# A per-channel filter on TensorE: products that stream 32 columns where 8 are wanted

## The chip, the cores and the metric

The kernel runs on one core of a Trainium2 chip. The metric is the device time of one execution in microseconds (us). A core has five engines that matter here: TensorE (PE, matrix products; its weight loads are listed apart as PEld), VectorE (DVE), ScalarE (ACT), GpSimd (POOL) and SyncE (SP, which issues the DMAs). Each works through its own instructions in program order and waits for others through semaphores. The profile also gives the clock that TensorE was granted: 1.00 is 2.4 GHz and 0.50 is 1.2 GHz.

## What is computed

The program is two layers over x of 128 sequences x 64 tokens x 128 channels: an attention to a context, a quantised gated FFN, then a second attention with a state-space filter (below), and a small mixture of experts on the first 256 tokens. Of the reference, the part around the change is this, with most of the layer left out:

```python
def s4d(x, log_dt, A_re, A_im, C_re, C_im, D_skip):
    ...
    K = 2.0 * jnp.einsum('dn,dnl->dl', dC, powers).real
    n = 2 * L
    Kf = jnp.fft.rfft(K, n=n, axis=-1)
    xf = jnp.fft.rfft(x, n=n, axis=1)
    y = jnp.fft.irfft(xf * Kf.T[None], n=n, axis=1)[:, :L]
    return y + x * D_skip
...
c_t = jnp.einsum('btg,bgd->btd', attn_mean, V)
x = layernorm(x_text, g_norm_in, b_norm_in)
scale_in, shift_in = jnp.split(c_t @ W_film_in + b_film_in, 2, axis=-1)
x = x * (1.0 + mod_gate * scale_in) + mod_gate * shift_in
y = s4d(x, log_dt, A_re, A_im, C_re, C_im, D_skip)
scale_out, shift_out = jnp.split(c_t @ W_film_out + b_film_out, 2, axis=-1)
y = y * (1.0 + mod_gate * scale_out) + mod_gate * shift_out
xt = x_text + y
h = layernorm(xt, g_ffn, b_ffn)
h = jax.nn.gelu(h @ W1 + b1, approximate=False) @ W2 + b2
```

The filter is a causal convolution over the 64 tokens of a sequence, with taps of its own for each of the 128 channels. The kernel does it as one 64x64 Toeplitz matrix per channel.

## The kernel before

All data is float32. TensorE does a float32 product as two instructions, so that the trace holds two records for each product in the code (2048 filter products are 4096 records).

The second attention, `second_attention`, works on 16 quads of 512 tokens (8 sequences each; a tile is 128 tokens, which are two sequences on the two halves of the 128 partitions). Its work is cut into half-quad steps x. In each step every engine runs a `body(x)` whose parts belong to different quads, so that the stages of several quads overlap; the order on each engine is that of `body`, written out without loops. On TensorE a step is: `film_in` (L1536), `film_out` (L1545) or `back` (L1584) on alternate steps, `turn` (L1570), `front` (L1476 to L1481), `scores` (L1498), `mean` (L1510), `hidden` (L1577), `attend` (L1524), and last, on some steps, `filter_tokens` (L1562).

`filter_tokens(c, i)` is called for steps 6 and 7, 10 and 11, 14 and 15 and so on: two calls, here called the first piece and the second piece, for each pair of quads c, then two steps without. There are 16 pieces. A piece takes 64 of the 128 channels (k from 0 to 31, in two halves) for 8 tiles; the weights of a product are the Toeplitz matrix `v.tb[r, ch, :]` of one channel for one half of the partitions (64 rows, 64 columns), and the 8 columns that it streams are `xc[r, tiles, ch]`, that channel's tokens of 8 sequences. In `xc` the channels of a tile lie side by side, so that the 8 columns are 512 bytes apart. `half` and `b` choose one of the four 64x64 quarters of the array: the partitions read are those of b, the partitions written those of b or of the other half. The results go to two PSUM banks (`same` and `other`), 8 columns per channel side by side: 32 channels x 8 columns fill columns 0 to 255. A piece is thus 128 products, which is 256 records.

ScalarE's `filtered` (L1702) waits for the piece and copies both banks back into `xc`. Behind that copy in ScalarE's order stand `norm` (L1620) and, as the first thing of the next step, `selection` (L1669), on which POOL's `selected` (L1805), VectorE's `total_of` (L1889) and `inverse` (L1896), POOL's `probs` (L1815) and TensorE's `mean` (L1510) follow one another. VectorE's `out_scale` (L1923) waits for the second piece's copy; `out_shift` (L1931) behind it frees the PSUM bank that `back` (L1584) needs. VectorE's own long work in each step is the selection of the 32 largest scores (L2032, L2034).

TensorE's instructions are read from memory as it goes: the profile shows them as the DMA queue of kind "instruction".

Of the kernel before, what the change touches and what calls it, by code (L numbers as in the profile page):

```python
# [33 lines left out]
D = 128  # L34
# [1231 lines left out]
def half_there(x):  # L1266
    return 0 <= x < HALVES
# [6 lines left out]
def quad_at(x, start):  # L1274

    q = (x - start) // 2
    return q if (x - start) % 2 == 0 and quad_there(q) else None
# [5 lines left out]
def filter_piece(x):  # L1283

    c, i = divmod(x - (2 * CHUNK + 2), 2 * CHUNK)
    return (c, i) if i < 2 and 0 <= c < QUADS // CHUNK else None


def evicted_by_scalar():

    order = Order()
    for x in range(FIRST_STEP, LAST_STEP):
        odd, piece = x % 2, filter_piece(x)
        q = quad_at(x, TURNED)
        if q is not None:
            order.add("turned", q)
        if half_there(x + 2):
            for k in FRONT[odd]:
                order.add(*k, (x + 2) // 2)
        if q is not None:  # L1300
            for c in range(4):
                order.add("hidden", q, c)
        if piece:
            for half in range(2):
                order.add("filter", *piece, half)
    return order


def read_by_vector():

    order = Order()
    for x in range(FIRST_STEP, LAST_STEP):
        if half_there(x - 2):
            order.add("in", x - 2)
        q = quad_at(x, FILM_OUT)
        if q is not None:
            for i in range(2):
                order.add("out", q, i)
        q = quad_at(x, BACK)
        if q is not None:  # L1320
            order.add("back", q)
    return order


def second_attention(nc, a, g):


    v = g.v
# [2 lines left out]
    GONE = -2.0 ** 127  # L1331
    HQ, UT, XC, CT, RE = 6, 4, 4, 3, 3
    RB, DB = 3, 3
    rnum, dnum = evicted_by_scalar(), read_by_vector()
    with ExitStack() as stack:
        m = Memory(nc, stack, "sa")
# [39 lines left out]
        xc = m.sb("xc", (P, XC * QT, D))  # L1376
# [74 lines left out]
        def _(pe):  # L1451

            def slot(*use):
                n = rnum(*use)
                wait(pe, r_used, n - RB + 1)
                return ring[n % RB]
# [92 lines left out]
            def filter_tokens(c, i):  # L1549
                if (c, i) == (0, 0):  # L1550
                    pe.wait_ge(v.t_in, 16 * 2 * (D // v.CHANNELS))
                pe.wait_ge(d_used, dnum("in", 2 * CHUNK * (c + 1) - 1) + 1)
                same, other = slot("filter", c, i, 0), slot("filter", c, i, 1)
                first = QT * (CHUNK * c % XC)
                tiles, n = slice(first, first + CHUNK * QT), CHUNK * QT
                for k in range(D // 4):
                    for half, to in enumerate((same, other)):
                        ch = half * D // 2 + i * D // 4 + k
                        for b in range(2):
                            r = slice(b * SEQ, b * SEQ + SEQ)  # L1560
                            w = slice((b ^ half) * SEQ, (b ^ half) * SEQ + SEQ)
                            last = pe.matmul(to[w, k * n:k * n + n], v.tb[r, ch, :], xc[r, tiles, ch],  # L1562
                                             start=True, stop=True)
                last.then_inc(r_ready, 2)

# [22 lines left out]
            def body(x):  # L1588
                piece = filter_piece(x)
                film_in(x - 2)  # L1590
                q = quad_at(x, FILM_OUT)
                if q is not None:
                    film_out(q)
                q = quad_at(x, BACK)
                if q is not None:
                    back(q)
                turning = quad_at(x, TURNED)
                if turning is not None:
                    turn(turning)
                front(x + 2)  # L1600
                scores(x + 1)
                mean(x - 1)
                if turning is not None:
                    hidden(turning)
                attend(x - 1)
                if piece:
                    filter_tokens(*piece)
# [714 lines left out]
```

## Time and profile before

| | us |
|---|---|
| median of three runs | 1544.22 (1542.84 to 1546.13) |
| the profiled execution | 1543.36 |
| its span, first to last instruction | 1541.6 |
| mean granted TensorE clock over the span | 0.85 |
| second attention, roughly 840 to 1490 us of the span | 650 |
| the experts, behind it | 50 |

In the profile's table of 40 slices each is 38.5 us wide; the second attention is the slices from the 23rd on. A line of the timeline reads: start in us, length in us, engine, line, operation, the tile written and the tiles read, the shape (rows*columns of the weights, then the streamed operand as partitions x columns), the number of records, and in brackets how long the engine was idle before it and who ended that.

### The profile page before, as it was taken

What the parts mean: (1) busy time and instruction counts of PE and PEld (TensorE: products, weight loads), DVE (VectorE), ACT (ScalarE), POOL (GpSimd) and SP (SyncE); (2) the same over time, 40 slices, a digit from 0 to 9 for tenths busy, and PEclk for the clock granted to TensorE, in tenths of its full rate; (3) what the DMA queues carried; (4) which work ended last, traced back from release to release, by engine and by line L of the source; (5) the groups of instructions that cost most, each with busy time, mean ns of one, the idle gap of its engine ahead of it and who ended that gap; (6) DMA issues with size and microseconds to landing.
All of it is one profiled execution on the core that took longest, in us unless ns stands there. A gap on an engine that the chain in (4) does not pass through costs nothing. (4 is left out here: it accounts for less than half of the span.)

```text
span 1541.6 us, 33990 instructions
## 1 busy us (share of the span) xinstructions
PE 1211.2 (79%) x12415; PEld 825.3 (54%) x12415; DVE 1067.7 (69%) x4911; ACT 813.1 (53%) x1499; POOL 467.6 (30%) x672
## 2 busy tenths in 40 slices
PE   1878999999996476656666788898989888888864
PEld 0455666666655232212266456676767666666643
DVE  2487665666668566997964797877786869685235
ACT  1455555555552136875743444566665757564441
POOL 0122232322322100000001443445555545454460
PEclk9999999999997698887978655687888878786887
DMA  8000010000000710000000080100000000000000
GB/s 191 23 16 23 14 26 14 26 14 17 22 14 1 92 18 0 0 0 0 0 0 11 6 121 6 48 7 7 15 14 14 14 15 13 22 8 9 16 21 11
DMA packets 66866, 34.22 MB, mean 22 GB/s; under 512 B 38634, under 2 KB 62644, under 8 KB 66708
## 3 DMA queue, kind: packets, MB, share of 16 engines
q1 hardware_dynamic: 66708, 32.14, 10.4%
q8 instruction: 96, 1.57, 0.4%
q14 instruction: 62, 0.51, 0.1%
HBM read 23.55 MB, written 8.59 MB: 21 GB/s over the span
## 5 line engine op out<-in xcount | busy, mean ns | idle before, releaser
L2034 DVE MATCH_REPLACE8 sa_rest<-sa_m,sa_rest 128x64 f32<-128x64 f32 x768 | 150.3, 208 | 0.0
L833 DVE TENSOR_TENSOR at_sd<-at_s,at_mk 128x512 f32<-128x512 f32 x64 | 44.2, 690 | 134.7 <-PE at_s L683 134.4
L782 POOL TENSOR_TENSOR at_pr<-at_sd,at_sm 128x512 f32<-128x512 f32 x64 | 67.0, 1047 | 190.0 <-DVE at_sm L844 190.0
L2032 DVE MAX8 sa_m<-sa_rest 128x8 f32<-128x64 f32 x768 | 106.0, 210 | 0.4
L1562 PE MATMUL sa_ring<-sa_xc,mix_tb 64*64 64x8 f32 x4096 | 90.0, 224 | 10.3 <-issue 10.3
L1805 POOL TENSOR_TENSOR sa_rest<-sa_so,sa_rest 128x512 f32<-128x512 f32 x32 | 40.6, 1268 | 189.2 <-ACT sa_rest L1669 102.5
L1562 PEld LDWEIGHTS sa_ring<-sa_xc,mix_tb 64*64 64x64 f32 x4096 | 87.6, 176 | 14.4 <-issue 12.6
L751 ACT COPY at_pts<-at_pt 128x512 f32<-128x512 f32 x64 | 37.5, 586 | 103.9 <-PE at_pt L691 103.8
L1584 PE MATMUL sa_d<-g_w,sa_hid 128*128 128x128 f32 x512 | 76.0, 319 | 17.4 <-DVE sa_xq L1931 14.6
L1584 PEld LDWEIGHTS sa_d<-g_w,sa_hid 128*128 128x128 f32 x512 | 73.5, 232 | 25.7 <-issue 20.8
L683 PEld LDWEIGHTS at_s<-at_kt,at_qt 64*64 64x64 f32 x2048 | 66.2, 137 | 37.5 <-ACT at_qt L665 11.4
L1039 PE MATMUL gate_p<-ffn_h_t,g_up_t 128*128 (+1 forms) x96 | 59.0, 765 | 33.3 <-DVE ffn_peak L1091 28.0
L1476 PE MATMUL sa_ring<-sa_ht,g_m 128*96 128x512 f32 x128 | 75.5, 722 | 10.8 <-ACT sa_ht L1637 10.8
L955 POOL PARTITION_ALL_REDUCE ffn_top<-ffn_top x5 | 1.8, 355 | 260.6 <-DVE ffn_top L941 248.9
L1498 PEld LDWEIGHTS sa_s<-sa_ctxt,sa_qm 98*128 98x128 f32 x512 | 66.0, 205 | 27.5 <-ACT sa_ctxt L1639 16.0
L1702 ACT COPY sa_xc<-sa_ring 64x256 f32<-64x256 f32 (+1 forms) x48 | 28.3, 590 | 95.8 <-PE sa_ring L1562 95.2
L1577 PE MATMUL sa_ring<-sa_nt,g_w 128*128 128x512 f32 x128 | 74.5, 729 | 3.5 <-ACT sa_nt L1718 3.5
L1498 PE MATMUL sa_s<-sa_ctxt,sa_qm 98*128 98x64 f32 x512 | 66.9, 288 | 13.0 <-ACT sa_ctxt L1639 13.0
L683 PE MATMUL at_s<-at_kt,at_qt 64*64 64x64 f32 x2048 | 74.8, 224 | 0.0
L1128 PE MATMUL up_p<-ffn_h_t,g_up_t 128*128 (+1 forms) x96 | 47.5, 639 | 32.5 <-PEq L1021 17.3
L714 PE MATMUL at_o<-s_wo,at_ct 128*128 128x128 f32 x512 | 72.0, 287 | 0.8 <-ACT at_ct L757 0.8
L691 PE MATMUL at_pt<-g_ident,at_pr 128*128 128x128 f32 x256 | 44.7, 300 | 32.0 <-POOL at_pr L782 32.0
(310 smaller groups left out, 3182.3 us busy)
## 6 DMA issues: line engine op xcount, KB each, us to landing
at_mk<-mask_rows SPq DMA_DIRECT2D x16, 256.0 KB, 3.8
skewed_taps<-g_taps_sb SPq DMA_DIRECT2D x1, 4096.0 KB, 32.9
mix_tb<-skewed_taps SPq DMA_DIRECT2D x16, 256.0 KB, 6.6
out<-g_x SPq DMA_DIRECT2D x16, 256.0 KB, 2.4
at_ctxn<-in_ctx SPq DMA_DIRECT2D x16, 192.0 KB, 2.6
sa_ctxn<-in_ctx SPq DMA_DIRECT2D x16, 192.0 KB
g_x<-in_x SPq DMA_DIRECT2D x2, 512.0 KB, 6.3
mix_wgu<-in_L_ffn_gate_up_proj SPq DMA_DIRECT2D x1, 1024.0 KB
```

Source lines behind the costliest of these rows:

```text
L683: last = pe.matmul(sp_[t % 2][r, c0:c0 + SEQ], qt[r, u, p, tok], kt[r, u, p, tok], start=True, stop=True)
L714: last = pe.matmul(op[:, t * P:t * P + P], ct[:, t % 2, p, :], s4.wo[:, p, :], start=(p == 0), stop=(p == PAIRS0 - 1))
L782: pool.tensor_tensor(pr[:, t % 2, :, :], sd[:, n % DEEP, :, :], sm[:, n % DEEP, :].unsqueeze(2).to_broadcast([P, 8, SEQ]), ALU.mult).then_ ...
L1039: last = pe.matmul(group[u][:, c, :], g.up_t[:, c * P:c * P + P], f.piece(q), start=True, stop=True)
L1128: last = pe.matmul(group[u][:, c, :], g.up_t[:, c * P:c * P + P], f.piece(q), start=True, stop=True)
L1476: last = pe.matmul(to[0:C, :], g.m1[:, k, :], ht[:, q % 2, :], start=True, stop=True)
L1498: last = pe.matmul(sps[:, c0:c0 + SEQ], qm[:, q % 2, 2 * t + b, p * P:p * P + P], ctxt[:, q % 2, tok], start=True, stop=True)
L1562: last = pe.matmul(to[w, k * n:k * n + n], v.tb[r, ch, :], xc[r, tiles, ch], start=True, stop=True)
L1577: pe.matmul(to[:, :], g.w1[:, c * P:c * P + P], nt[:, :], start=True, stop=True).then_inc(r_ready, 1)
L1584: last = pe.matmul(to[:, t * P:t * P + P], hid[:, c, t * P:t * P + P], g.w2[:, c, :], start=(c == 0), stop=(c == 3))
L2032: last = dve.max(m8[:, par, k, k8, :], src[:, k, :])
L2034: last = dve.match_replace(r[:, k, :], m8[:, par, k, k8, :], src[:, k, :], GONE)
```

## The change

The products of a piece stream the columns of up to four neighbouring channels instead of one, still with the weights of one channel. Only the first 8 columns of a result are wanted. The other 24 land in the columns of the next three channels and are overwritten by the products of those channels, which come later. Towards the end of a piece the number of channels falls to 3, 2 and 1, so that nothing is written beyond column 255.

```diff
     HQ, UT, XC, CT, RE = 6, 4, 4, 3, 3
     RB, DB = 3, 3
+    WIDE = 4
     rnum, dnum = evicted_by_scalar(), read_by_vector()
...
                         for b in range(2):
                             r = slice(b * SEQ, b * SEQ + SEQ)
                             w = slice((b ^ half) * SEQ, (b ^ half) * SEQ + SEQ)
-                            last = pe.matmul(to[w, k * n:k * n + n], v.tb[r, ch, :], xc[r, tiles, ch],
+                            more = slice(ch, ch + min(WIDE, D // 4 - k))
+                            cols = xc[r, tiles, more].rearrange("p t c -> p c t")
+                            last = pe.matmul(to[w, k * n:k * n + n * (more.stop - ch)], v.tb[r, ch, :], cols,
                                              start=True, stop=True)
                 last.then_inc(r_ready, 2)
```

No instruction is added, removed or moved, on any engine; the lines of the changed kernel are numbered one to three higher. On TensorE the instructions of a second piece and its neighbours stood so before:

```order
L1498 MATMUL sa_s<-sa_ctxt,sa_qm 128x64 x8
L1510 MATMUL sa_au<-g_pairsum,sa_rest 128x64 x4
L1524 MATMUL sa_au<-sa_amb,sa_ctxn 96x128 x2
L1562 MATMUL sa_ring<-sa_xc,mix_tb 64x8 x128
L1536 MATMUL sa_d<-g_film,sa_ut 128x256 x2
L1479 MATMUL sa_ring<-g_ident,sa_hq 128x128 x4
```

and in the changed kernel they are these, the same 128 products, of which 116 stream 32 columns:

```order
L1499 MATMUL sa_s<-sa_ctxt,sa_qm 128x64 x8
L1511 MATMUL sa_au<-g_pairsum,sa_rest 128x64 x4
L1525 MATMUL sa_au<-sa_amb,sa_ctxn 96x128 x2
L1565 MATMUL sa_ring<-sa_xc,mix_tb 64x32 x116
L1565 MATMUL sa_ring<-sa_xc,mix_tb 64x24 x4
L1565 MATMUL sa_ring<-sa_xc,mix_tb 64x16 x4
L1565 MATMUL sa_ring<-sa_xc,mix_tb 64x8 x4
L1537 MATMUL sa_d<-g_film,sa_ut 128x256 x2
L1480 MATMUL sa_ring<-g_ident,sa_hq 128x128 x4
```

Nothing has moved; only the width of the streamed operand and of the result differs.

## Rows read from the trace of the kernel before

**Rows 1.** The page: granted clock in tenths by slice; instruction queue (packets, MB).

```profile
PEclk9999999999997698887978655687888878786887
...
q8 instruction: 96, 1.57, 0.4%
```

**Rows 2.** Waits from 940 to 1480 us: us in total, times, longest.

```profile
ACT sa_xc L1702 <- PE sa_ring L1562: 95.2, 16, 8.5
```

**Rows 3.** Timeline of PE around a first piece.

```profile
1091.18 4.01 PE L1562 MATMUL sa_ring<-sa_xc,mix_tb 64*64 64x8 f32 x178
1095.88 2.31 PE L1562 MATMUL sa_ring<-sa_xc,mix_tb 64*64 64x8 f32 x78 [0.68 <-issue]
1098.12 2.07 PE L1536 MATMUL sa_d<-g_film,sa_ut 97*128 97x256 f32 x4
1099.99 3.25 PE L1545 MATMUL sa_d<-g_film,sa_ut 97*128 97x256 f32 x8
1103.08 0.60 PE L1570 MATMUL sa_ring<-g_ident,sa_nq 128*128 128x128 f32 x4
...
1108.39 1.06 PE L1510 MATMUL sa_au<-g_pairsum,sa_rest 128*128 128x64 f32 x8
```

**Rows 4.** Timeline of PE around a second piece, and two steps on.

```profile
1115.00 3.78 PE L1562 MATMUL sa_ring<-sa_xc,mix_tb 64*64 64x8 f32 x242
1119.72 0.57 PE L1562 MATMUL sa_ring<-sa_xc,mix_tb 64*64 64x8 f32 x14 [0.94 <-issue]
1120.22 2.07 PE L1536 MATMUL sa_d<-g_film,sa_ut 97*128 97x256 f32 x4
1124.96 6.24 PE L1584 MATMUL sa_d<-g_w,sa_hid 128*128 128x128 f32 x32 [2.66 <-DVE sa_xq L1931]
...
1139.86 1.89 PE L1545 MATMUL sa_d<-g_film,sa_ut 97*128 97x256 f32 x8
...
1155.40 3.81 PE L1584 MATMUL sa_d<-g_w,sa_hid 128*128 128x128 f32 x32
```

**Rows 5.** Stretches of 1 us: length, PE busy (records touched), clock, DMA, GB/s.

```profile
1167.00:1168.00 1.00, 1.00 (x70) 0.80 0.40 86
1168.00:1169.00 1.00, 1.00 (x48) 0.50 0.97 273
```

**Rows 6.** The first and last of the 16 pieces, PE's timeline.

```profile
946.84 7.01 PE L1562 MATMUL sa_ring<-sa_xc,mix_tb 64*64 64x8 f32 x256
...
1458.89 2.86 PE L1562 MATMUL sa_ring<-sa_xc,mix_tb 64*64 64x8 f32 x182
1462.93 1.27 PE L1562 MATMUL sa_ring<-sa_xc,mix_tb 64*64 64x8 f32 x74 [1.19 <-issue]
```

**Rows 7.** First attention, PE's timeline: products in two and in four quarters.

```profile
62.49 3.78 PE L635 MATMUL at_ring<-at_ctxt,s_wk 96*128 96x512 f32 x4 [2.57 <-ACT at_kt L665]
...
101.55 1.99 PE L635 MATMUL at_ring<-at_ctxt,s_wk 96*128 96x512 f32 x4 [1.15 <-ACT at_kt L665]
...
300.57 1.15 PE L683 MATMUL at_s<-at_kt,at_qt 64*64 64x64 f32 x32
...
303.12 0.69 PE L704 MATMUL at_c<-at_pts,at_vq 64*64 64x64 f32 x32
```

**Rows 8.** Timelines of VectorE, POOL and ScalarE behind the two pieces.

```profile
1103.72 0.69 DVE L1889 TENSOR_REDUCE sa_sm<-sa_rest 128x8 f32<-128x512 f32 x1 [6.39 <-POOL sa_rest L1805]
...
1122.18 0.76 DVE L1923 TENSOR_TENSOR sa_xq<-sa_d,sa_xc 128x256 f32<-128x256 f32 x2 [8.26 <-ACT sa_xc L1702]
...
1137.30 1.11 DVE L2032 MAX8 sa_m<-sa_so 128x8 f32<-128x64 f32 x8 [1.51 <-ACT sa_so L1650]
...
1154.83 0.75 DVE L1931 TENSOR_TENSOR sa_xq<-sa_d,sa_xq 128x256 f32<-128x256 f32 x2
...
1106.42 1.04 POOL L1815 TENSOR_TENSOR sa_rest<-sa_rest,sa_sm 128x512 f32<-128x512 f32 x1
...
1100.08 1.65 ACT L1620 ACTIVATE sa_nq<-sa_xq,sa_nbf,sa_mv 128x128 f32<-128x128 f32 x4
```

## The prediction

> **What bounds the kernel now.** I read the page first for the clock. In the slices of the second attention the granted clock is 6 to 9 tenths, where the first attention has 9 [rows 1]. Then the waits between 940 and 1480 us: the largest is ScalarE waiting for the filter, 95.2 us in 16 times [rows 2]. Then PE's timeline around the pieces. TensorE is idle for little in the stretch, and each piece stands between two chains of waits. The first piece of a pair starts at 1091.18 and the product behind it at 1098.12, so it takes 6.9 us; the second takes 5.2 us (1115.00 to 1120.22) [rows 3, 4]. The first of the 16 took 6.9, the last 5.3 [rows 6]; measured so from start to the start of what follows, all 16 add up to 99.2 us, 6.2 each. While they run VectorE has nothing to do: it waits 6.39 us behind the first piece and 8.26 us behind the second [rows 8].
>
> **What the clock does there.** In the piece that starts at 1166.38 TensorE is busy without a break, yet the clock goes from 1.00 to 0.50 within 1167 to 1168 and stays there [rows 5]. In the second piece of rows 4, 242 records pass in 3.78 us before the clock falls: less 0.2 us for the last to drain, 14.8 ns a record. At 0.50 the 256 records of the very first piece take 7.01 us, 26.6 ns each [rows 6]. So a record's price nearly doubles with the clock: it is set by TensorE (weight loading, as the next part shows), not by the columns. Behind the piece the low clock stays: L1545 takes 3.25 us for 8 records (it takes 1.89 where the clock is full), and L1584 takes 6.24 us, where it takes 3.81 at full clock [rows 3, 4]. The pieces are therefore slow themselves and make what follows them slow.
>
> **The change, part by part.** It adds no instruction, wait or transfer. It gives 116 of 128 products 32 columns in place of 8, and that has two effects.
>
> *The price of the columns.* The trace has no 32-column product in a quarter of the array, so I bound it by rows with 64. L704 streams 64 columns in 64x64 quarters, goes through all four as the filter does, and takes 0.69 us for 32 records; less 0.2 us, 15 ns a record. L683 streams 64 columns too but uses two of the four quarters, and takes 1.15 us, 30 ns a record [rows 7]. The filter alternates four quarters, so I take the row of L704: 32 columns cost what 8 do, since even 64 add nothing to the 14.8 ns. The other end is 30 ns a record, 7.7 us a piece. Below nothing the price can't be: the weight loads are all still there. One thing differs from L704: its columns are contiguous, those of `xc` are 512 bytes apart. With 8 columns a tile has 4 x 14.8 = 59 ns for them, so at most 7.4 ns a column can be hidden now; at that price 32 columns would cost 59 ns a record and 15 us a piece. That is the far end, and I don't think it near, because a record at half the clock costs just 1.8 times as much, as a limit in TensorE would have it and one in memory would not.
>
> The Trainium skill (SBUF — State Buffer, "Door 1: The DMA port swizzle") has a rule that speaks against the change: reads that go on to a new 16-byte line each time pay a penalty, and every column here is on a new line. [...] By it the slow rival below would be the likely one. No row of this trace shows such a penalty, nor can 8 columns under a weight load show it.
>
> *The clock.* The second effect is the one that should move the time. Where the full array streams 64 to 512 columns a product, as in L1498 to L1577, the clock is mostly full; it falls in the pieces of 8 columns, and after waits. With four times the columns in four quarters at once the array gets steady work in a piece, and I expect the clock to hold at 1.00 through it. How much that is worth:
>
> - A piece at full clock throughout: 256 x 14.8 ns is 3.8 us, plus one stop of PE on "issue" of 0.9 to 1.2 us such as stands in rows 4 and 6. PE and PEld have 24,830 instructions, the instruction queue 96 packets [rows 1], so one brings some 259 instructions, or 130 records of a piece with their weight loads; at full clock these are used up in 1.9 us, and the stop remains. That makes 5.0 us. Against 6.2, 16 times: **-19 us**. (All of it counts, since ScalarE and VectorE wait for the piece.) The bounds are -14 (two stops in some pieces) and -21.
> - Behind a first piece: L1536 and L1545 would end 2 us earlier, but L1570 must await ScalarE's L1620, done at 1101.73, so it gains 1.3 us (from 1103.08). Then L1510 waits for POOL's L1815, done at 1107.46; now it starts at 1108.39 [rows 3, 8]. What is late next is thus the chain ScalarE, POOL, VectorE, POOL, which no clock shortens, and 0.9 us is left. Eight times: **-7 us** (-4 to -10).
> - Behind a second piece: L1584 must wait for VectorE's L1931 whatever the clock does; PE will be idle 3.6 us there rather than 2.66. After such a wait the clock falls by itself: in the first attention L635, behind a wait of 2.57 us, takes 3.78 us for the four records that take 1.99 elsewhere [rows 4, 7]. So L1584 will be slow in part in any case. Full clock would give 2.4 us, of which VectorE lets through 1.5: its L2032 at 1137.30 had waited that long, and its L1931 at 1154.83 then holds PE's second L1584, which starts at 1155.40 [rows 4, 8]. I take 0.9, between 0 and 1.5. Eight times: **-7 us** (0 to -12).
>
> Sum: -33 us against the profiled execution of 1543.4 us (its span and 1.8 us around it), which stands 0.9 below the median: **1510 us**. With all terms at their ends this case reaches from 1500 to 1525; where the clock also rises earlier in the first pair of pieces, which now run wholly at 0.50, a few us less, 1497.
>
> **The rivals.**
>
> *The clock still falls in the first pieces.* Ahead of them TensorE does little (L1510, a wait, L1524), and there the clock falls early, 1 to 2 us into the piece; the second pieces follow the dense L1577, and it falls late or not [rows 4, 5]. If 32 columns can't make up for the sparse stretch ahead, the first pieces keep their 6.6 us and what is behind them stays slow: 8 x 1.6 and 7 us are not gained, leaving -13: **1530 us**. For it: the early fall. Against: only the piece's own part of that stretch changes, and it becomes four times as dense.
>
> *The clock does not care for columns in quarters.* Everything stays as it is: **1543 us**. What speaks for it is that L1562 counts as fully busy now and the clock falls all the same. By the Trainium skill (TensorE: Matmul & The Clock Gate, "Why this matters for your kernels") the way to keep the clock is to leave no idle gaps, and this change closes none, so it would give just this. The trace disagrees: the clock fell at 1167 in a stretch with PE busy all through [rows 5]. Against it further: L704 and L683 stand in the first attention, whose clock is full.
>
> *Slower: the columns are not hidden.* If the quarters don't overlap when all stream 32 strided columns, a record costs the 30 ns of L683 even at full clock: 7.7 us a piece, 16 x 1.5 = +24, less the 14 gained behind: **1553 us**. The point from which this decides is 27 ns a record (a piece of 7.1 us): below, the clock pays for it, above, the change loses. At the far end, 59 ns, it is 16 x 9 - 14 = +130 us, 1673.
>
> **How the numbers follow.** The forecast has a chance of 0.64, the fall in the first pieces 0.14, no effect 0.07, slower 0.15. The first two are faster by over 0.2% (3 us, about what a measurement of this kernel can tell from no change): 0.78 faster, 0.07 within, 0.15 slower. The range goes from 1497, the low end of the forecast, up to 1546, past the case without effect; the slow rival is left out, and a little of the forecast's lower tail.
>
> **What would show it.** Right, if the pieces in the changed profile take about 5 us each from start to the start of what follows, with 14 to 16 ns a record, clock at 1.00 in them, and one stop on "issue"; if L1545 takes 1.9 us; if ScalarE's wait for L1562 falls from 95 to some 76 us; and if L1584 behind a second piece is still partly slow. First pieces of over 6 us beside second pieces of 5 mean the first rival. Records at 27 ns with the clock at 1.00 mean the last. I would be wrong altogether if the clock held and the time did not fall: then some chain through VectorE or POOL, which I take for slack, set the pace.

## Result, and the profile after

| | before | after |
|---|---|---|
| median, six runs each | 1543.53 (1540.91 to 1546.13) | 1534.03 (1527.37 to 1539.06) |
| profiled execution | 1543.36 | 1539.06 |
| its span | 1541.6 | 1537.3 |
| mean granted clock over the span | 0.85 | 0.874 |

The ratio is 0.9936 (0.991 to 0.9963): faster by 0.64%, 9.5 us, where 33 us had been forecast. The profiled execution of after is the slowest of its six, so that the two traces differ by 4.3 us only. Two of the 19 executions of the kernel before that ran beside e1 to e4 took 2244.99 and 2778.23 us; they count as slow runs and are left out of the ratios, and nothing here says what held them up.

Over the 16 pieces and the stretches around them, measured from the start of a piece to the start of what follows, the two traces divide so:

| us, sums | before | after | forecast |
|---|---|---|---|
| 16 pieces | 99.2 | 96.1 | 80 |
| between the pieces of a pair, 8 | 121.4 | 118.1 | 114 |
| behind the second piece, to the next first one, 7 | 296.7 | 296.1 | 290 |
| start of the first piece / last piece to the end | 946.8 / 77.4 | 949.2 / 77.8 | as before |

The page of after: the granted clock by slice (against [rows 1]), and the filter among the costliest groups (busy, mean ns of one, then idle time ahead of it by what ended it).

```profile
PEclk9989999999997698887979665699989888887987
...
L1565 PE MATMUL sa_ring<-sa_xc,mix_tb 64*64 64x32 f32 (+3 forms) x4096 | 86.2, 258 | 10.9 <-issue 10.9
```

From the 29th slice on the clock is mostly 9 or 8 tenths, where it was 6 to 8. The waits of after from 940 to 1480 us (us in total, times, longest) answer to [rows 2]:

```profile
ACT sa_xc L1705 <- PE sa_ring L1565: 91.7, 16, 8.1
```

ScalarE's wait for the filter fell by 3.5 us, from 95.2; some 76 us had been forecast. PE's timeline in after, around the same two pieces as [rows 3, 4]:

```profile
1090.34 3.38 PE L1565 MATMUL sa_ring<-sa_xc,mix_tb 64*64 64x32 f32 x178
1094.96 1.50 PE L1565 MATMUL sa_ring<-sa_xc,mix_tb 64*64 64x32 f32 x78 [1.24 <-issue]
1096.40 1.13 PE L1537 MATMUL sa_d<-g_film,sa_ut 97*128 97x256 f32 x4
1097.36 1.89 PE L1546 MATMUL sa_d<-g_film,sa_ut 97*128 97x256 f32 x8
1100.06 0.66 PE L1573 MATMUL sa_ring<-g_ident,sa_nq 128*128 128x128 f32 x4 [0.80 <-ACT sa_nq L1623]
...
1105.80 1.10 PE L1511 MATMUL sa_au<-g_pairsum,sa_rest 128*128 128x64 f32 x8 [0.22 <-POOL sa_rest L1818]
1106.74 3.91 PE L1580 MATMUL sa_ring<-sa_nt,g_w 128*128 128x512 f32 x8
...
1111.02 4.37 PE L1565 MATMUL sa_ring<-sa_xc,mix_tb 64*64 64x32 f32 x242
1116.14 0.41 PE L1565 MATMUL sa_ring<-sa_xc,mix_tb 64*64 64x16 f32 x14 [0.76 <-issue]
1116.48 1.13 PE L1537 MATMUL sa_d<-g_film,sa_ut 97*128 97x256 f32 x4
1121.22 5.91 PE L1587 MATMUL sa_d<-g_w,sa_hid 128*128 128x128 f32 x32 [3.60 <-DVE sa_xq L1934]
```

Here the change does what it was forecast to do. The clock holds through the first piece, L1546 takes 1.89 us and not 3.25, and L1511 now waits for POOL, 0.22 us. But the 178 records of the first part take 3.38 us. Less 0.2 us for the last to drain that is 17.9 ns a record, and 242 records in 4.37 us are 17.2, where [rows 4] has 14.8. The second thing stands 145 us later:

```profile
1236.27 7.01 PE L1565 MATMUL sa_ring<-sa_xc,mix_tb 64*64 64x32 f32 x256
1243.21 2.07 PE L1537 MATMUL sa_d<-g_film,sa_ut 97*128 97x256 f32 x4
1245.08 3.59 PE L1546 MATMUL sa_d<-g_film,sa_ut 97*128 97x256 f32 x8
```

This piece is as slow as the first in [rows 6]. Stretches of after, PE alone (length, busy and records touched, clock, DMA, GB/s): the first two lie at the ends of this piece, the third in the piece at 1090.34.

```profile
1236.00:1237.00 1.00, 1.00 (x30) 0.50 0.07 16
1242.00:1243.00 1.00, 1.00 (x48) 0.50 0.00 0
...
1090.50:1093.50 3.00, 3.00 (x178) 1.00 0.59 155
```

The clock is at 0.50 when the piece at 1236.27 begins, and 7 us of filter products don't raise it. Four of the 16 pieces went so (949.21, 968.86, 1236.27, 1382.43; 6.94 to 7.12 us each). Eleven ran at 1.00 throughout, with 17.2 to 17.9 ns a record ahead of the stop and one stop each of 0.45 to 1.55 us, and took 5.2 to 6.4 us. In one the clock fell near its end.

Two of these four pieces are first pieces of a pair. Ahead of them TensorE waits 0.86 and 0.62 us for ScalarE, and the clock fell in the wait or just behind it, 1.4 us before the piece at 1236.27 and 0.8 us before the one at 1382.43. The other two are the first pair, ahead of which it was low already.

### The profile page after: what moved, and what is told of

It is laid out like the page before. It is cut to its first block and busy times, and to the rows that moved or that the text cites. A ratio compares the mean times of both kernels' runs of the same rounds, so it can differ in the third digit from the quotient of the medians.

```text
span 1537.3 us, 33990 instructions
## 1 busy us (share of the span) xinstructions
PE 1199.2 (78%) x12415; PEld 811.2 (53%) x12415; DVE 1067.6 (69%) x4911; ACT 813.0 (53%) x1499; POOL 468.2 (30%) x672
## 5 line engine op out<-in xcount | busy, mean ns | idle before, releaser
L1565 PE MATMUL sa_ring<-sa_xc,mix_tb 64*64 64x32 f32 (+3 forms) x4096 | 86.2, 258 | 10.9 <-issue 10.9
L1565 PEld LDWEIGHTS sa_ring<-sa_xc,mix_tb 64*64 64x64 f32 x4096 | 83.3, 164 | 16.0 <-issue 14.4
L1587 PE MATMUL sa_d<-g_w,sa_hid 128*128 128x128 f32 x512 | 71.7, 307 | 24.0 <-DVE sa_xq L1934 21.7
L1587 PEld LDWEIGHTS sa_d<-g_w,sa_hid 128*128 128x128 f32 x512 | 69.5, 221 | 29.7 <-issue 24.7
L1499 PEld LDWEIGHTS sa_s<-sa_ctxt,sa_qm 98*128 98x128 f32 x512 | 65.6, 204 | 26.2 <-ACT sa_ctxt L1642 14.7
L1580 PE MATMUL sa_ring<-sa_nt,g_w 128*128 128x512 f32 x128 | 71.4, 697 | 3.5 <-ACT sa_nt L1721 3.5
L635 PE MATMUL at_ring<-at_ctxt,s_wk 96*128 96x512 f32 x128 | 67.7, 667 | 4.6 <-ACT at_kt L665 4.6
L1128 PE MATMUL up_p<-ffn_h_t,g_up_t 128*128 (+1 forms) x96 | 46.1, 623 | 30.1 <-ACT up_ut L1140 15.4
```

Source lines behind the costliest of these rows:

```text
L635: last = pe.matmul(slot[:, :], s4.wk[:, k * P:k * P + P], ctxt[:, u, :], start=True, stop=True)
L1499: last = pe.matmul(sps[:, c0:c0 + SEQ], qm[:, q % 2, 2 * t + b, p * P:p * P + P], ctxt[:, q % 2, tok], start=True, stop=True)
L1565: last = pe.matmul(to[w, k * n:k * n + n * (more.stop - ch)], v.tb[r, ch, :], cols, start=True, stop=True)
L1580: pe.matmul(to[:, :], g.w1[:, c * P:c * P + P], nt[:, :], start=True, stop=True).then_inc(r_ready, 1)
L1587: last = pe.matmul(to[:, t * P:t * P + P], hid[:, c, t * P:t * P + P], g.w2[:, c, :], start=(c == 0), stop=(c == 3))
```

## Experiments

Twelve runs of eleven kernels, each beside runs of the kernel before on the same chip (medians there 1544.4 to 1545.4). Diffs are against the changed kernel. "Pieces" is the sum over the 16, as in the table above, from the one profiled execution: that of e1 is 6.5 us under its median, that of e2 11 us above. "ns a record" is the mean over stretches of at least 100 records at full clock without a stop, each less 0.2 us for the last to drain. The kernel before has 14.7 by this measure, after 17.4.

| kernel | filter columns | median, us | ratio to before (95%) | ns a record at full clock | pieces, us |
|---|---|---|---|---|---|
| after (e12_again) | 32, spread | 1532.79 | 0.9926 (0.9901 to 0.9951) | 17.4 | 93.7 |
| e1_contig32 | 32, side by side | 1534.0 | 0.9939 (0.9915 to 0.9962) | 14.8 | 89.4 |
| e2_wide2 | 16, spread | 1545.57 | 1.0001 (0.9977 to 1.0026) | 14.7 | 104.0 |
| e3_wide8 | 64, spread | 1550.69 | 1.005 (1.0032 to 1.0068) | 28.1 | 117.2 |
| e4_wide16 | 128, spread | 1622.16 (one run) | none | 46.1 | 190.5 |
| e5_contig64 | 64, side by side | 1532.7 | 0.9913 (0.9886 to 0.9941) | 14.9 | 91.3 |
| e6_fill | 32, spread, filler behind | 1538.66 | 0.9958 (0.9931 to 0.9985) | 17.4 | 105.7 |
| e7_major8 | 64, other layout | 1524.3 | 0.9844 (0.9783 to 0.9904) | 14.9 | 92.4 |
| e8_major8fill | the same, filler behind | 1526.22 | 0.9886 (0.9818 to 0.9954) | 14.9 | 96.2 |
| e9_major1 | 8, other layout | 1542.43 | 0.9985 (0.9965 to 1.0004) | 14.7 | 101.8 |
| e10_major4 | 32, other layout | 1534.68 | 0.9935 (0.9908 to 0.9962) | 14.8 | 93.9 |
| e11_major8 | e7 again, more rounds | 1522.91 | 0.9869 (0.9836 to 0.9901) | 14.9 | 91.3 |

### What makes a record dearer

**e1_contig32** streams as many columns, but side by side; its filter results are not those of the reference.

```diff
-                            cols = xc[r, tiles, more].rearrange("p t c -> p c t")
+                            cols = xc[r, first + k % n, 0:n * (more.stop - ch)]
```

> The changed kernel, whose products read 32 columns that lie side by side (4 bytes apart) in one tile instead of 8 tokens of four channels (512 bytes apart); the filter's result is therefore not the right one, everything else is as in the changed kernel. In the changed kernel a record costs 17.3 ns at full clock (242 records in 4.37 us, less 0.2) where 8 columns cost 14.8. Theory A, the spread-out read is what costs the 2.5 ns: here 14.8 to 15 ns, a piece about 5.0 us at full clock, and 16 x 0.6 = 10 us less where all pieces have it. Theory B, it is the number of columns or the way the quarters share two PSUM banks: 17.3 ns as before and the same time as the changed kernel, 1534 us.

Its PE timeline in the third piece:

```profile
1014.57 3.16 PE L1565 MATMUL sa_ring<-sa_xc,mix_tb 64*64 64x32 f32 x201
1019.02 0.99 PE L1565 MATMUL sa_ring<-sa_xc,mix_tb 64*64 64x32 f32 x55 [1.29 <-issue]
```

201 records in 3.16 us, less 0.2, are 14.7 ns each. So it isn't the number of columns that costs 2.6 ns a record, it is that they are 512 bytes apart. The time, however, is the changed kernel's. A record cheaper by 2.6 ns is 0.66 us in a piece. But the stops on "issue" sum to 16.7 us in 14 pieces here, 1.19 each, against 10.9 in 12, 0.91 each; and this trace too has two pieces at half the clock and two in which it falls.

**e2_wide2**, **e3_wide8** and **e4_wide16** change one number, to 2, 8 and 16.

```diff
-    WIDE = 4
+    WIDE = 2
```

> The changed kernel with the columns of two channels in a product, 16 instead of 32. If the clock in a piece goes by how many columns the quarters stream (theory A), it falls in more of the pieces than with 32, and the time is between 1534 and 1543.5, near 1540. If it goes only by the phase in which the pieces happen to fall (theory B), the pieces look like those with 32 columns and the time is 1534 or, with a cheaper record (15 to 16 ns), 1530.

> The changed kernel with the columns of eight channels, 64. Theory A: a piece of 32 columns can hold a full clock but not bring it back (in the changed kernel four pieces that began at 0.50 stayed there for 7.0 us); with 64 columns the clock rises inside such a piece, all pieces past the first of a pair run mostly at 1.00. If the record's price stays at 15 to 18 ns, the time is 1515 to 1525. Theory B: the price goes with the strided columns, 17.3 ns x 4 quarters / 32 columns = 2.2 ns a column and quarter, so a record takes 35 ns and a piece 8.9 us: 16 x 3 us more than with 32, 1575 to 1585, in spite of the clock.

> The changed kernel with the columns of sixteen channels, 128. If the quarters stream side by side at full rate, a record takes twice what 64 contiguous columns set as a floor, some 27 to 30 ns at full clock, a piece 7.3 us: the time is about 1565. If a strided column costs 2.2 ns a quarter, a record takes 69 ns and a piece up to 16 us: 1680 or more. The clock is at 1.00 in all pieces either way, some us after their start.

PE in stretches, e2_wide2 (from the start of its first piece at 1094.87) and then e3_wide8 (its very first piece, which starts at 944.45):

```profile
1094.90:1095.90 1.00, 1.00 (x73) 1.00 0.00 0
1095.90:1096.90 1.00, 1.00 (x54) 0.53 0.75 197
1097.00:1098.00 1.00, 1.00 (x48) 0.50 0.78 225
```
```profile
944.50:946.00 1.50, 1.50 (x49) 0.50 0.17 30
946.00:948.00 2.00, 2.00 (x76) 0.82 0.32 86
948.00:951.00 3.00, 3.00 (x116) 1.00 0.03 5
```

With 16 columns the clock falls as with 8, and the time is the time before, where near 1540 us had been expected. With 64 it stayed at 1.00 in 14 pieces, and the two that began at 0.50 rose inside. Its mean clock is 0.896, well above the changed kernel's, and the stretches between the pieces of a pair sum to 111.1 us, 7 less than in after. It is slower than before all the same, since the records, 28.1 ns, cost more than the clock gives back. Neither theory had this time: they gave 1515 to 1525 and 1575 to 1585 us. PE's timeline, e3_wide8, then e4_wide16:

```profile
1088.83 7.34 PE L1565 MATMUL sa_ring<-sa_xc,mix_tb 64*64 64x64 f32 x256
```
```profile
1105.27 11.88 PE L1565 MATMUL sa_ring<-sa_xc,mix_tb 64*64 64x128 f32 x256
```

A piece of 7.3 us has no stop on "issue". Columns spread out thus cost 14.7, 17.4, 28.1 and 46 ns a record for 16, 32, 64 and 128: all hidden at 16, nearly at 32, and from there the price grows with their number. For 128 the two estimates, 27 to 30 and 69 ns, lie on either side of it. The slow rival had put its deciding point at 27 ns a record; 28.1 ns gave +0.5%.

**e5_contig64** asks whether that is the width or the spread: the reads of e1_contig32 with `WIDE = 8`, again with other filter results.

> 64 columns a product, read side by side in one tile (4 bytes apart), so that the filter's result is not the right one; otherwise the changed kernel. With 64 columns 512 bytes apart a record cost 28.2 ns. Theory A, the price is that of the spread-out read: here 15 ns a record as L704 in the first attention, a piece of 5.0 to 5.4 us at full clock, the clock at 1.00 from the second piece on, as with the 64 spread-out columns; the pieces add up to some 83 us (after the change: 96), the stretches between the pieces of a pair to 111 us (118): about 1515 us. Theory B, quarters that all stream 64 columns get in each other's way in the filter's order of banks: 28 ns and the 1551 us of the 64 spread-out columns.

Its PE timeline in one second piece:

```profile
1110.27 1.96 PE L1565 MATMUL sa_ring<-sa_xc,mix_tb 64*64 64x64 f32 x114
1113.24 2.06 PE L1565 MATMUL sa_ring<-sa_xc,mix_tb 64*64 64x64 f32 x128 [1.01 <-issue]
1116.73 0.41 PE L1565 MATMUL sa_ring<-sa_xc,mix_tb 64*64 64x16 f32 x14 [1.43 <-issue]
```

15.4 and 14.5 ns a record: 64 columns side by side cost what 8 do, as L704 in [rows 7] says, and spread out they cost twice as much. The forecast for this kernel, 1515 us, was missed by 18 us. The rows show one reason. Between the two stops stand 128 records, with their weight loads 256 instructions. That is what one packet of the instruction queue brings by the arithmetic of [rows 1]. A piece needs two of them, and at 14.8 ns a record each lasts 1.9 us. Other transfers are no part of it: in the two stops no DMA packet starts.

```profile
1110.30:1112.20 1.90, 1.90 (x115) 1.00 0.04 9
1112.30:1113.20 0.90, 0.00 (x0) 1.00 0.00 0
1113.30:1115.20 1.90, 1.90 (x128) 1.00 0.03 9
1115.35:1116.70 1.35, 0.00 (x0) 1.00 0.00 0
```

The trace's list of DMA packets shows that the stop is a wait for instructions. Each packet of the instruction queue has 16,384 bytes. One started at 1114.36, 1.12 us after the end of the first stop, and took 0.93 us, and TensorE went on 1.44 us after that, at 1116.73. It is the same everywhere: the 12 traces with stops inside the pieces (before and all runs but e3 and e4) have 172 of them, and each ends 1.16 to 1.61 us after such a packet has landed, though the stops themselves last from 0.2 to 2.4 us. In the 18 pieces with two stops it is 3.47 to 4.03 us from the end of one to the end of the next, with records of 14.7 ns as with records of 17.4. Spread over 128 records, 3.47 us is 27 ns a record, and pieces with records of 28.1 ns, or wholly at half the clock (26.6 ns), have no stop.

The other reason is the clock between the pieces, which this kernel leaves low for 3 to 7 us in several pairs.

### What is behind the second piece

**e6_fill** keeps TensorE at work while it waits for L1934 (L1931 before): the two `film_in` products behind a second piece are computed four times.

```diff
-                for i in range(2):
+                behind = filter_piece(x + 1)
+                for i in list(range(2)) * (4 if behind and behind[1] == 1 else 1):
```

> The changed kernel with the product of film_in behind a second piece made four times over instead of once (24 products more in all, same result each time), which fills the 3.6 us in which TensorE waits there for VectorE. My step in the prediction: the low clock of L1587 behind that wait costs 2 us and VectorE lets 1.5 of it through, so 8 x 1 to 1.5 = 8 to 12 us less than the changed kernel, 1523. Rival: the stretch from a second piece to the next first piece (46 us before and after the change, though its time at low clock went from 14 to 7 to 10 us) is set by ScalarE, POOL and VectorE: L1587 takes 3.8 us and the stretch stays 46 us, 1534.

PE's timeline behind one second piece, in after and in e6_fill:

```profile
1044.26 1.13 PE L1537 MATMUL sa_d<-g_film,sa_ut 97*128 97x256 f32 x4
1048.99 6.17 PE L1587 MATMUL sa_d<-g_w,sa_hid 128*128 128x128 f32 x32 [3.60 <-DVE sa_xq L1934]
```
```profile
1046.36 5.41 PE L1538 MATMUL sa_d<-g_film,sa_ut 97*128 97x256 f32 x16
1051.60 3.74 PE L1588 MATMUL sa_d<-g_w,sa_hid 128*128 128x128 f32 x32
```

L1588 takes 3.74 us and not 6.17, and where four pairs in the middle have 45.8 to 47.2 us up to the next pair, they now have 44.6 to 45.1: VectorE lets 1.6 of the 2.4 us through against after, 1.1 against e12_again. The seven stretches together are 6.1 us shorter than in after (290.0). So where TensorE has work instead of the wait, the stretch gets shorter, which the better clock in the piece had not brought about. The kernel, for which 1523 us had been expected, is not faster for it, because the pieces of this trace take 105.7 us: three began at half the clock, and five have two stops, 1.9 to 2.6 us together. The trace has 84 records more, which is 42 products (seven second pieces by six), and not the 24 of the text above. With their weight loads they move the places at which the packets end, so the longer pieces may be their doing; no run here separates it from chance.

### A layout in which the wide read is contiguous

Here `xc` is stored with the channel outside and the tile inside, so that the 8 columns of one channel are 32 bytes in a row and the next channel's begin 64 bytes on.

```diff
-        xc = m.sb("xc", (P, XC * QT, D))
+        xc = m.sb("xc", (P, D, XC * QT))
...
-                            cols = xc[r, tiles, more].rearrange("p t c -> p c t")
+                            cols = xc[r, more, tiles]
...
-                        ins = act.copy(to[:, first:first + n, ch:ch + per].rearrange("p t c -> p c t"),
+                        ins = act.copy(to[:, ch:ch + per, first:first + n],
...
-                to = xc[:, QT * (q % XC) + 2 * par:QT * (q % XC) + 2 * par + 2, :]
+                to = xc[:, :, QT * (q % XC) + 2 * par:QT * (q % XC) + 2 * par + 2].rearrange("p d t -> p t d")
```

**e7_major8** has this and `WIDE = 8`; **e8_major8fill** adds the filler of e6_fill; **e9_major1** and **e10_major4** have the layout with `WIDE = 1` and `WIDE = 4`; **e11_major8** is e7_major8 once more; **e12_again** is the changed kernel itself.

> The right result with xc kept channel by channel (a channel's 16 tokens of the ring side by side), so that the 8 columns of one channel are 32 contiguous bytes, and 64 columns a product. VectorE and ScalarE write and read xc in pieces 64 bytes apart instead. Theory A (the spread-out read costs): 15 to 20 ns a record, clock at 1.00 in the pieces, 1515 to 1525, if VectorE and ScalarE pay nothing for their new strides; each 0.1 us more of L1702, L1917 or L1923 costs 2 to 5 us in all. Theory B (width in quarters): 28 ns, 1551.

> The channel-major version with 64 columns and the four-fold film_in product together. If the stretch behind a second piece is let go by VectorE, 8 to 12 us under the version without filling; if not, the same as it. The likely best version: 1505 to 1520.

> The channel-major layout alone, with the 8 columns of the kernel before. The version with 64 columns in this layout took 1524; in it ScalarE's copy L1705 takes 368 ns instead of 591 and VectorE's L1920 and L1926 575 instead of 406 and 415. If the layout's gain is ScalarE's, 3 copies of a piece are 0.67 us shorter, 16 x 0.67 = 11 us, less 2 x 0.16 us x 8 behind the second pieces, so 1535 here, and 11 of the 20 us are not the wide products'. If the gain is the clock's alone: 1544 here.

> The channel-major layout with 32 columns, as the changed kernel has. Records at 15 ns rather than 17.3 (reads of 32 contiguous bytes), and as in the changed kernel a piece that begins at 0.50 stays there, some 7 us. Between the 8-column and the 64-column version of this layout, about 1527; the same as with 64 columns if clock lifted inside a piece is worth little.

> The channel-major layout with 64 columns again, with more rounds: 1520 to 1525. Pieces that begin at 0.50 rise to 1.00 within; theory: 2 to 6 us under the version with 32 columns.

> The changed kernel itself beside the others on the same chip: 1534 with a spread of some 10 us, since it depends on where the falls of the clock come to lie how many of the 16 pieces begin at 0.50 (4 in the profile shown, which has 1539; 2 or 3 in a run of 1530).

The layout itself has two effects, which the groups of after and of e7_major8 by line show (busy, mean ns of one, idle ahead):

```profile
L1705 ACT COPY sa_xc<-sa_ring 64x256 f32<-64x256 f32 (+1 forms) x48 | 28.4, 591 | 92.3 <-PE sa_ring L1565 91.7
```
```profile
L1705 ACT COPY sa_xc<-sa_ring 64x256 f32<-64x256 f32 (+1 forms) x48 | 17.7, 368 | 87.4 <-PE sa_ring L1565 86.8
...
L1920 DVE TENSOR_TENSOR sa_xc<-sa_d,sa_xt 128x256 f32<-128x256 f32 x32 | 18.4, 575 | 0.1
```

ScalarE's copy writes in rows and takes 368 ns instead of 591. VectorE's two operations on `xc` take 575 ns, where they take 406 and 415 in the changed kernel. With 8 columns (e9) the sum of both can't be told from nothing, so of the two times worked out, 1535 if the gain of the layout is ScalarE's and 1544 if it is all the clock's, it is nearer the second. With 32 (e10) the kernel is as fast as the changed one, though records cost 14.8 ns: the stops grow to 19.7 us in all (3.1 in one piece), and two pieces began at 0.50 and stayed there; 1527 us had been expected. With 64 (e7, e11) it is 1.3% faster than before, by the run with more rounds: 1522.9 us, as expected (1520 to 1525), and 10 less than the changed kernel on the same chip (e12). It is also 12 less than e10, twice what had been expected at most. In the traces 9 us of that lie between the pieces of a pair (108.8 us against 117.8), where the clock is low for 20 us in all and for 44 in e10. The filler of e8 shortens the stretches behind the second pieces again (288.5 us) and lengthens the pieces again (96.2, with 23 us of stops), and brings nothing: 1526, where 1505 to 1520 had been expected. A piece of e11_major8 that begins at half the clock, PE's stretches and timeline:

```profile
1083.80:1085.00 1.20, 1.20 (x45) 0.50 0.03 8
1085.00:1086.00 1.00, 1.00 (x56) 0.61 0.99 235
1086.00:1087.00 1.00, 1.00 (x82) 1.00 0.80 230
```
```profile
1083.78 3.79 PE L1565 MATMUL sa_ring<-sa_xc,mix_tb 64*64 64x64 f32 x178
1088.13 1.34 PE L1565 MATMUL sa_ring<-sa_xc,mix_tb 64*64 64x64 f32 x78 [0.56 <-issue]
1089.40 1.13 PE L1537 MATMUL sa_d<-g_film,sa_ut 97*128 97x256 f32 x4
...
1300.49 1.85 PE L1565 MATMUL sa_ring<-sa_xc,mix_tb 64*64 64x64 f32 x109
1303.86 2.06 PE L1565 MATMUL sa_ring<-sa_xc,mix_tb 64*64 64x64 f32 x128 [1.52 <-issue]
1307.33 0.52 PE L1565 MATMUL sa_ring<-sa_xc,mix_tb 64*64 64x24 f32 x19 [1.41 <-issue]
```

The first is over in 5.6 us, and L1537 behind it takes 1.13, not 2.07. The second ran at 1.00 from its start and still took 7.3 us, with two stops of 1.5 and 1.4. The whole of this kernel's stops ahead of L1565 is in its page, and below it that of e3_wide8:

```profile
L1565 PE MATMUL sa_ring<-sa_xc,mix_tb 64*64 64x64 f32 (+7 forms) x4096 | 72.1, 226 | 18.8 <-issue 18.7
```
```profile
L1565 PE MATMUL sa_ring<-sa_xc,mix_tb 64*64 64x64 f32 (+7 forms) x4096 | 118.3, 288 | 0.0
```

18.7 us of stops at 14.9 ns a record, 10.9 in the changed kernel at 17.4, none at 28.1. The faster the records pass, the more of it comes back as a stop.

The clock in the pieces, over the profiled executions with 32 columns (after, e1, e6, e10, e12) and with 64 (e3, e5, e7, e8, e11): 12 pieces with 32 began at 0.50, and none rose; 14 with 64 began at 0.50, and all rose inside the piece. The clock can still fall: it did in 11 of the 80 pieces with 32 columns and in 4 of the 80 with 64. With 8 columns in the same two layouts (before, e9) it fell in 26 of the 28 pieces that began at 1.00. As e1, e5, e7, e10 and e11 have the records of the 8 columns, 14.8 and 14.9 ns, it is the number of columns that holds the clock, and not that the products take longer.

One piece with 32 columns did win the clock back. In e12_again, PE's timeline and stretches:

```profile
1383.39 5.73 PE L1565 MATMUL sa_ring<-sa_xc,mix_tb 64*64 64x32 f32 x256
```
```profile
1383.40:1384.40 1.00, 1.00 (x45) 0.58 0.00 0
1384.40:1387.00 2.60, 2.60 (x109) 0.50 0.02 6
1387.00:1389.00 2.00, 2.00 (x127) 1.00 0.01 4
```

It began at 1.00, the clock fell 0.2 us in and was back 3.6 us in. So that 32 columns can't raise the clock, as the expectation of e3 has it, is not so; they did it in one piece of the 14 that began low or fell at once, where with 64 all 16 did.

Most of the other falls stand beside the stops. Nine of the 11 with 32 columns came 4.7 to 6.8 us into a piece, during or behind a stop of 1.4 to 2.1 us, and two of the four with 64 behind stops of 1.8 and 2.4 us. Of the 52 pieces with 32 columns that began at 1.00 and had no stop so long, two lost the clock, both within 0.3 us of their start. A cheaper record, with its longer stops, can thus cost some of the clock that the columns had held; no run separates the two.

## Why the prediction missed

It had the direction and the mechanism, and its size was three and a half times too large. The time, 1534, is inside the range only because the range takes in the rivals up to 1546: the forecast's own case ended at 1525.

**"32 columns cost what 8 do" failed.** They cost 17.4 ns and not 14.8. The row of L704 was the right one for their number (e5: 14.9 for 64) and the wrong one for how they lie. The argument that a record at half the clock costs 1.8 times as much, so that memory isn't its limit, held for 8 columns and told nothing of 32, which have less cover. The prediction named the penalty and gave it to the slow rival alone, at 27 ns and above; a part of it inside the forecast was not priced. The Trainium skill (SBUF — State Buffer, "Specifications (TRN2)") says that a read which crosses to a new 16-byte line each time pays a penalty. The runs agree: 28.1 against 14.9 ns for the same 64 columns, and with 32 bytes in a row nothing at all (e7: 14.9). At 32 columns what shows of it is 2.6 ns a record: 12 pieces by 0.66 us, **8 us** of the trace. But e1 takes it away and is no faster: the stops grow by 0.3 us a piece, nearly half of the 0.66, and what is left, some 5 us, is not above what the clock makes of the times from run to run.

**"The clock holds at 1.00 through it" failed where the piece began low.** For pieces that began at 1.00 it holds, 11 of 12 times. The prediction had read pieces at half the clock as a consequence of 8 columns alone. It hadn't asked what the same piece does if it inherits the low clock, though the first of them, low from its start to its end, stood in [rows 6]. It also counted twice: the sum takes all 16 pieces at 5.0 us, the first pair among them, and a rise in the first pair comes once more as an extra. Four pieces at 7.0 in place of 5.0 us are **8 us**. With 64 columns they rise (e3, e5, e7, e8, e11). The times vary with it: the six runs of the changed kernel go from 1527.37 us at a mean clock of 0.885 to 1539.06 at 0.874. The spread itself, 12 us, isn't new: the kernel before has 5 us in its six runs, but 13 to 14 in each longer series beside the experiments.

**"One stop of 0.9 to 1.2 us"** holds on average for the changed kernel (0.91 in 12 pieces). It would not have held had the record stayed at 14.8 ns: there it is 1.2 to 1.4 (e1, e5, e10, e11), with two stops and 2.4 to 3.3 us in one to three pieces of five traces (e5, e7, e8, e10, e11). A piece of 5.0 us was thus not to be had as a rule: the pieces at full clock take 5.6 us in after and 5.2 in e1.

**Behind the first piece, "-0.9 us, and the chain through POOL is late next".** The chain is there, as forecast: L1511 waits 0.22 us for L1818. Where the clock held through the whole stretch it takes 14.6 us and before it took 15.5 to 16.9, more gain than forecast, because L1580 also runs at full clock. But in five of the eight the clock was low for 5 to 13 us; three of them take 15.8 to 17.7 (the other two, of the first and the last pair, have less work in them). The sum is -3.3 us for -7.

**Behind the second piece, "L1584 will be slow in part in any case; I take 0.9, between 0 and 1.5".** The mechanism is right and the size is wrong. L1587 waits the 3.60 us that were forecast and then takes 5.3 to 6.2 us, so that the stretch loses 0.1 us and not 0.9. The lower bound was the value, or near it, in this trace as in the others with 32 columns but e6 (e1 and e12, 293.8, lose 0.4 each; in e10, 298.9, the stretches grow by 0.3). e6_fill shows the rest of that step too: where TensorE has work in the wait, more than 0.9 comes through.

**The sum.** Missing against the forecast in the two traces: pieces 16, behind first pieces 4, behind second ones 6 to 7, and 3 us that come from a first piece that starts 2.4 us later and an end 0.4 later, which the change doesn't touch. That is 29, as between 1510 and 1539. With the median it is 24.

**The rivals.** "The clock does not care" is refuted: of the first pieces that began at 1.00 (the first pair left out), 17 of 20 with 8 and 16 columns lost the clock within 2.3 us, and four of 58 with 32 and 64. "The clock still falls in the first pieces" gave 1530 us, nearest to the time measured. Its mechanism is there in two of the seven first pieces behind the first pair: the clock fell in the sparse stretch ahead of 1236.27 and 1382.43, and 32 columns didn't make up for it. In the other five the clock held, all or nearly all the way. That the number came so near is luck, as it reckoned with neither the dearer record nor the first pair at 7.0 us a piece. "The columns are not hidden" is this kernel with 64 spread columns, 1550.69 us, and 1553 had been worked out for 30 ns.

**What stays open.** What decides that a piece begins at half the clock isn't settled: the changed kernel has four such pieces in one trace and one in the other, from the same program. Of the stops the end is known, 1.2 to 1.6 us behind the landing of a packet. What asks for a packet sooner or later, and so whether a stop takes 0.5 or 1.5 us, is not.

## What to carry over

A streamed operand wider than it needs to be can be used to keep TensorE's clock, and past 16 columns here it was free only where what it reads lies side by side: first make the layout so, then widen (1522.9 us here, where four times the columns gave 1533 to 1535 in either layout, eight times in the old one 1551, and the new layout alone nothing). If a row is to stand for a new operation, take one with the same stride, and not only the same shape. If a change raises a clock, price what each piece does when it begins at the low one, and look for the next limit in the same place: here a packet of instructions takes 3.5 us from one stop to the next, and the products use it up in 2.

## What the runs showed of the hardware

- Float32 columns 512 bytes apart, 64x64 products in all four quarters: 14.7, 14.7, 17.4, 28.1 and 46 ns a record for 8, 16, 32, 64 and 128 columns (before, e2, after, e3, e4). Side by side, 14.8 for 32 and 14.9 for 64 (e1, e5); in runs of 32 bytes, 14.8 and 14.9 (e10, e11).
- TensorE stops between packets of instructions: 128 records with their weight loads, 256 instructions, 16,384 bytes. All 172 stops inside pieces end 1.16 to 1.61 us after a packet has landed, and two in a row end 3.47 to 4.03 us apart. At 14.8 ns a record the stops are mostly 0.6 to 1.8 us each and up to 3.3 us in a piece (e8); at 28.1 ns, or in a piece wholly at half the clock, there is none. The Trainium skill (Runtime: NRT & Kernel Launch, "Instruction fetch mechanics") says that instructions come in blocks of 256, the next while the current one executes, and that crossing a block is mostly hidden. The 256 agrees with the 128 records between two stops in e5_contig64. The hiding doesn't at this rate: 18.7 us of stops in e11_major8.
- The pieces of this kernel lost the clock with 8 and with 16 columns a product (26 of 28 and 12 of 13 that began at 1.00) and mostly kept it with 32 (11 of 68 lost it) and with 64 (4 of 66). Of those that began at 0.50 none rose with 32 columns and all 14 did with 64; one with 32 that fell at its start rose (e12). TensorE's busy share, 1.00 in the stretches at the start of the pieces before and in e2, e3 and e12, doesn't tell them apart.
- A better mean clock is not a better time: e3_wide8 has 0.896 and 1550.69 us, e11_major8 has 0.884 and 1522.91.
